# The second cross-attention without its turns: exponentials in the layout of x, head sums by a mask product

**Profile.** One profiled execution on the slowest core, in us unless ns is written; L12 is line 12 of the kernel. 1 busy time (PEld: TensorE's weight loads), 2 busy tenths in 40 slices (PEclk: granted clock), 3 DMA queues, 4 the chain that ended last, 5 costly groups with the idle time before them and its releaser, 6 DMA issues. The chain is left out here.

```text
span 1518.4 us, 29972 instructions
## 1 busy us (share of the span) xinstructions
PE 1193.6 (79%) x8231; PEld 932.5 (61%) x8231; DVE 1017.2 (67%) x2648; ACT 765.9 (50%) x1833; POOL 733.9 (48%) x735
## 2 busy tenths in 40 slices
PE   4689999999999977600059665687999999989997
PEld 3466666666666666600059623455887888877885
DVE  7988888888788748699977687885433333333338
ACT  4678778777788732277745342111333333333331
POOL 3688788887888830000046362001355554544540
PEclk8999999999999986555579896557999999999998
DMA  7355445554455421240000003205669798999977
GB/s 248 119 169 161 131 152 165 167 161 143 140 161 167 149 79 62 81 155 0 0 1 0 0 1 123 74 2 205 167 115 266 165 230 262 276 263 273 274 161 277
DMA packets 92026, 218.06 MB, mean 144 GB/s; under 512 B 15200, under 2 KB 15456, under 8 KB 87328
## 3 DMA queue, kind: packets, MB, share of 16 engines
q1 hardware_dynamic: 73440, 172.17, 33.1%
q0 software_dynamic: 18496, 44.78, 15.0%
HBM read 125.29 MB, written 91.62 MB: 143 GB/s over the span
## 5 line engine op out<-in xcount | busy, mean ns | idle before, releaser
L1686 POOL DMA_INDIRECT xg<-normed,token_of x79 | 77.6, 982 | 236.1 <-DVE slot_weight L2149 114.7
L2130 DVE TENSOR_TENSOR xt_lo<-bank,xt_hi 128x512 fp32r<-128x512 f32 x89 | 61.6, 692 | 176.1 <-ACT xt_hi L1937 176.1
L1693 POOL DMA_INDIRECT routed<-out_sb,comb x79 | 125.4, 1588 | 74.6 <-DMA routed<-out_sb,comb 54.4
L595 POOL TENSOR_TENSOR folded<-eq 128x256 f32<-128x256 f32 x128 | 118.1, 923 | 87.6 <-ACT eq L554 87.2
L1803 PE MATMUL bank<-ring_hi,xt_hi 128*128 (+1 forms) x356 | 149.3, 419 | 10.4 <-SPq L1623 8.5
L1803 PE MATMUL bank<-ring_hi,xt_lo 128*128 (+1 forms) x356 | 141.9, 398 | 0.0
L1803 PE MATMUL bank<-ring_lo,xt_hi 128*128 (+1 forms) x356 | 140.7, 395 | 0.0
L1919 ACT ACTIVATE silu<-bank 128x256 f32<-128x256 f32 x95 | 36.6, 385 | 197.3 <-PE bank L1803 197.3
L601 POOL TENSOR_TENSOR pq_sb<-eq,rq 128x512 f32<-128x512 f32 x128 | 135.2, 1057 | 0.0
L687 DVE TENSOR_REDUCE nmax<-bank 128x1 f32<-128x512 f32 x128 | 88.1, 688 | 64.3 <-PE bank L445 61.9
L1221 PE MATMUL bank<-pre,y 128*128 128x128 f32 x128 | 17.9, 285 | 142.3 <-DVE y L1280 142.3
(11 more groups left out here) (346 smaller groups left out, 3511.8 us busy)
## 6 DMA issues: line engine op xcount, KB each, us to landing
ring_hi<-w_hi SPq DMA_DIRECT2D x18, 1536.0 KB, 7.7
ring_lo<-w_lo SPq DMA_DIRECT2D x18, 1536.0 KB, 12.9
w_hi<-piece_hi SPq DMA_DIRECT2D x96, 256.0 KB, 2.1
w_lo<-piece_lo SPq DMA_DIRECT2D x96, 256.0 KB, 2.4
piece<-in_wgu SPq DMA_DIRECT2D x64, 256.0 KB, 3.6
routed<-zeros SPq DMA_DIRECT2D x34, 256.0 KB, 3.1
piece<-in_wd SPq DMA_DIRECT2D x32, 256.0 KB, 3.0
comb<-routed SPq DMA_DIRECT2D x32, 256.0 KB, 4.7
```

The lines of the kernel that those rows point to most:

```text
L595: nc.gpsimd.tensor_tensor(folded[:, (s - 1) % 2, :, :], e[:, :, 0:D // 2], e[:, :, D // 2:D], ALU.add).then_inc(half_summed, 1)
L1686: G.indirect_dma_start(xg[:, j % 4, :], None, normed, bass.IndirectOffsetOnAxis(index, 0)).then_inc(xg_loaded[j % 4], 16)
L1693: G.indirect_dma_start(routed[a % 2], bass.IndirectOffsetOnAxis(row_to[:, a:a + 1], 0), out_sb[:, a % 3, :], None, compute_op=ALU.add).the ...
```

**Timings so far.**

| what | value |
|---|---|
| time, median of 3 runs (lowest to highest) | 1522.35 us (1519.39 to 1527.14) |
| the profiled execution: its time, its span | 1520.37 us, 1518.4 us |
| the block: offset of the norm (L1420) starts; first instruction of the next block (L1618) | 859.03; 934.79 us |
| granted TensorE clock at 860-880, 880-890, 890-900, 900-910, 910-920, 920-930 us | 0.72, 0.92, 0.91, 1.00, 0.83, 0.63 |
| VectorE busy at 880-890 and 900-910 us | 8.91, 8.84 of 10 us |
| TensorE (matmuls) busy at 880-890 and 900-910 us | 6.84, 5.86 of 10 us |
| TensorE busy at 840-860 us (block before), clock | 12.97 of 20 us, 0.94 |
| TensorE busy at 950-960 and 960-970 us (block after), clock | 7.07 and 7.76 of 10 us, 0.50 |
| VectorE per tile: maxima, subtraction, sums, inverse | 0.68, 0.63, 0.29, 0.54 us |
| VectorE per tile: update, bn_stats, bn_aggr, copy of the moments | 0.74, 0.69, 0.17, 0.15 us |
| ScalarE per tile: norm, exponentials, copy from PSUM | 0.80, 0.63, 0.60 us |
| the last update starts; the last step of ln_rstd starts | 929.68; 934.13 us |

**Reference program.**

```python
def _L1_xattn_ref(q, k, v):
    EMB_DIM = 64
    HEADS = 8
    B, C, N = q.shape
    H = HEADS
    dh = C // H
    qh = q.transpose(0, 2, 1).reshape(B, N, H, dh)
    kh = k.transpose(0, 2, 1).reshape(B, N, H, dh)
    vh = v.transpose(0, 2, 1).reshape(B, N, H, dh)
    qh = jax.nn.softmax(qh, axis=3)
    kh = jax.nn.softmax(kh, axis=1)
    kvs = jnp.einsum('bnhd,bnhe->bhde', kh, vh)
    out = jnp.einsum('bnhd,bhde->bnhe', qh, kvs)
    return out.transpose(0, 2, 3, 1).reshape(B, C, N)

x = x + jnp.tanh(g_xattn[1]) * _L1_xattn_ref(_layernorm(x, axis=-1), ctx_4096, ctx_4096)
```

**Change tried.** The exponentials are taken in the layout of x, straight from x with the norm as scale and bias, and no maximum is subtracted. A product with the block-diagonal mask of ones (8x8 blocks) gives each row its head's sum; the product with keys and values takes the plain exponentials. ScalarE forms the inverse of the sums as exp(-ln(sum)), and VectorE multiplies the product by it before the update. GpSimd keeps one small copy per tile.

```diff
-            y2c, q2, e2, p2, qT = (rc(n, [P, 2, N]) for n in ("y2c", "q2", "e2", "p2", "qT"))
+            e2, inv, logs2, shares = (rc(n, [P, 2, N]) for n in ("e2", "inv", "logs2", "shares"))
...
                 @block.tensor
...
-                    def turn(k, place):
...
-                    def back(k, place):
...
+                    def group_sums(k, place):
+                        at_least(pe, exp_rdy, k + 1)
+                        at_least(pe, log_rdy, k - 1)
+                        nc.tensor.matmul(psum[place][:, :], kv_mask, e2[:, place, :], start=True, stop=True).then_inc(sum_rdy, 1)
 
                     def product(k, place):
-                        at_least(pe, qT_rdy, k + 1)
+                        at_least(pe, exp_rdy, k + 1)
                         at_least(pe, kvf_rdy, k + 1)
-                        at_least(pe, x_rdy, k - 1)
-                        nc.tensor.matmul(psum[4 + place][:, :], kvf[:, place, :], qT[:, place, :],
+                        at_least(pe, share_rdy, k - 1)
+                        nc.tensor.matmul(psum[4 + place][:, :], kvf[:, place, :], e2[:, place, :],
                                          start=True, stop=True).then_inc(o_rdy, 1)
 
-                    staged(nc.tensor, ((back, 3), (turn, 0), (product, 3)), DEPTH)
+                    staged(nc.tensor, ((group_sums, 0), (product, 0)), DEPTH)
...
                 @block.scalar
                 def _(act):
+                    nc.scalar.preload_act_table_set("natural_log_exp_and_others")
                     at_least(act, offset_ready, 1)
...
                     def exps(k, place):
-                        at_least(act, sub_rdy, k + 1)
-                        at_least(act, p_rdy, k - 1)
-                        nc.scalar.activation(e2[:, place, :], q2[:, place, :], ACT.Exp).then_inc(exp_rdy, 1)
...
+                        at_least(act, sum_rdy, k - 1)
                         at_least(act, o_rdy, k - 1)
+                        nc.scalar.activation(e2[:, place, :], at(x_all, k), ACT.Exp, bias=at(offset, k),
+                                             scale=at(rstd, k)).then_inc(exp_rdy, 1)
+
+                    def logarithms(k, place):
+                        at_least(act, sum_rdy, k + 1)
+                        at_least(act, inv_rdy, k - 1)
+                        nc.scalar.activation(logs2[:, place, :], psum[place][:, :], ACT.Ln).then_inc(log_rdy, 1)
+
+                    def inverses(k, place):
+                        at_least(act, log_rdy, k + 1)
+                        at_least(act, share_rdy, k - 1)
+                        nc.scalar.activation(inv[:, place, :], logs2[:, place, :], ACT.Exp, scale=-1.0).then_inc(inv_rdy, 1)
+
+                    staged(nc.scalar, ((logarithms, 1), (exps, 0), (inverses, 1)), DEPTH)
...
-                    staged(nc.gpsimd, ((probs, 2), (halve, 1), (quarter, 1), (keys_values, 2)), DEPTH)
+                    staged(nc.gpsimd, ((keys_values, 0),), DEPTH)
...
                 @block.vector
...
+                    def share(k, place):
+                        at_least(dve, o_rdy, k + 1)
+                        at_least(dve, inv_rdy, k + 1)
+                        at_least(dve, x_rdy, k - 1)
+                        V.tensor_tensor(shares[:, place, :], psum[4 + place][:, :], inv[:, place, :], ALU.mult).then_inc(share_rdy, 1)
+
                     def update(k, place):
-                        at_least(dve, o_rdy, k + 1)
-                        V.scalar_tensor_tensor(out=at(x_all, k), in0=psum[4 + place][:, :],
-                                               scalar=tanh_g[:, 1:2], in1=at(x_all, k),
+                        at_least(dve, share_rdy, k + 1)
+                        V.scalar_tensor_tensor(out=at(x_all, k), in0=shares[:, place, :], scalar=tanh_g[:, 1:2], in1=at(x_all, k),
                                                op0=ALU.mult, op1=ALU.add).then_inc(x_rdy, 1)
...
-                    staged(nc.vector, ((sums_, 2), (row_maxima, 1), (inverse, 2), (shift, 1), (update, 4), (rows.second, 5),
-                                       (rows.first, 4), (rows.third, 5)),
-                           DEPTH, own, 2 * 3)
+                    staged(nc.vector, ((rows.second, 3), (share, 1), (rows.third, 3), (rows.first, 2), (update, 1)), DEPTH, own, 2)
```

More of the change, by code:

```diff
@@ L1317, in rc @@
                 return R.enter_context(nc.sbuf_tensor(name, shape, f32))
-            NG = N // DH1
-            y2c, q2, e2, p2, qT = (rc(n, [P, 2, N]) for n in ("y2c", "q2", "e2", "p2", "qT"))
+            e2, inv, logs2, shares = (rc(n, [P, 2, N]) for n in ("e2", "inv", "logs2", "shares"))
             offset = rc("offset", [P, T])
-            half_sums, quarter_sums = rc("half_sums", [P, 2, NG, DH1 // 2]), rc("quarter_sums", [P, 2, NG, DH1 // 4])
-            mx2, su2, rc2 = (rc(n, [P, 2, NG]) for n in ("mx2", "su2", "rc2"))
             kvf = rc("kvf", [P, 2, P])
-            names = ("c2_y", "c2_yT", "c2_sub", "c2_exp", "c2_rcp", "c2_p", "c2_pT", "c2_qT", "c2_o", "c2_kv", "c2_x")
-            y_rdy, y_trn, sub_rdy, exp_rdy, rcp_rdy, p_rdy, p_trn, qT_rdy, o_rdy, kvf_rdy, x_rdy = (sem(n) for n in names)
-            offset_ready, halved, quartered = Again(mt_done, 1), Again(ct_done, T), Again(ct_copied, T)
+            names = ("c2_exp", "c2_sum", "c2_log", "c2_inv", "c2_share", "c2_o", "c2_kv", "c2_x")
+            exp_rdy, sum_rdy, log_rdy, inv_rdy, share_rdy, o_rdy, kvf_rdy, x_rdy = (sem(n) for n in names)
+            offset_ready = Again(mt_done, 1)
             DEPTH = 5
[L1330 to L1334, removed]
             with nc.Block() as block:
@@ L1373, in exps @@
                     def exps(k, place):
-                        at_least(act, sub_rdy, k + 1)
-                        at_least(act, p_rdy, k - 1)
-                        nc.scalar.activation(e2[:, place, :], q2[:, place, :], ACT.Exp).then_inc(exp_rdy, 1)
-                    def copy(k, place):
-                        at_least(act, p_trn, k + 1)
-                        at_least(act, o_rdy, k - 1)
-                        nc.scalar.activation(qT[:, place, :], psum[2 + place][:, :], ACT.Copy).then_inc(qT_rdy, 1)
@@ L1383, in _ @@
-                    staged(nc.scalar, ((norm, 0), (copy, 3), (exps, 1)), DEPTH)
+                        at_least(act, sum_rdy, k - 1)
+                        at_least(act, o_rdy, k - 1)
+                        nc.scalar.activation(e2[:, place, :], at(x_all, k), ACT.Exp, bias=at(offset, k),
[4 more added lines that the diff above has]
+                        nc.scalar.activation(logs2[:, place, :], psum[place][:, :], ACT.Ln).then_inc(log_rdy, 1)
@@ L1416, in _ @@
                     V = nc.vector
-                    maxima, totals = [], []
                     rows = RowStats("c2", x_rdy)
@@ L1425, in update @@
-                        V.scalar_tensor_tensor(out=at(x_all, k), in0=psum[4 + place][:, :],
-                                               scalar=tanh_g[:, 1:2], in1=at(x_all, k),
+                        at_least(dve, share_rdy, k + 1)
+                        V.scalar_tensor_tensor(out=at(x_all, k), in0=shares[:, place, :], scalar=tanh_g[:, 1:2], in1=at(x_all, k),
                                                op0=ALU.mult, op1=ALU.add).then_inc(x_rdy, 1)
-                    def row_maxima(k, place):
-                        at_least(dve, y_trn, k + 1)
-                        maxima.append(own.mark(V.tensor_reduce(mx2[:, place, :], grouped(psum[place][:, :]), AX, ALU.max)))
```

**Predicted.** VectorE was taken to bound the old block. At 2.7 us a tile, 43 us for 16 tiles, 11 filling and emptying, 4 clock and 1 table gave about 59 us, 17 less: 1505 us, 8 times in 10 between 1498 and 1514.

**Outcome.** Faster: a run takes 1.4% less time than it did.

The changed kernel takes 1501.66 us (median of 4 runs, 1499.97 to 1504.45) against 1523.3 us (1519.39 to 1527.14) for the kernel before; the ratio is 0.986, 95% interval 0.983 to 0.989. The profiled execution took 1504.45 us with a span of 1502.5 us.

The account below looks back on a forecast made before the run.

Parts of the forecast that it names:

- VectorE bounds the old block: Second cross-attention's block before: VectorE's eight steps add up to 3.89 us a tile, updates stand 3.87 us apart.
- In the new block the loop of exponentials, sums and logarithm is the longest: New block, ScalarE and TensorE: 0.80, 1.10 and 0.60 make 2.50 us a tile, taken as 2.7 for gaps.
- Filling and emptying go from 14 to 11 us: Ends of the block: near 11 us against 14 before, as one tile's chain has fewer steps.
- TensorE's clock costs 4 us: Start of the new block: half clock after idling, 4.14 us a tile for 3 tiles, 4 us more.
- The way to a slower kernel: New block: half clock throughout, TensorE takes 66 us, kernel 1526 us; held unlikely, chance of slower 0.02.
- 1 us for ScalarE's table: New block: ScalarE's table adds 1 us to the block's time.
- 43 us for 16 paces: New block's tiles: at 2.7 us a tile, 16 tiles go from 62 to 43 us.
- the block's gain reaches the end in full: After the block: no DMA in it that the next block waits for, so the kernel loses the block's 17 us.

Follow-up runs that it names:

- 52.56 us: Changed kernel with the eight turns a tile put back on TensorE as pure load, results unread: 1499.92 us against 1518.53 us, ratio 0.9877.

**Why the prediction was right, and where it was not.**

**The main cause.** The block of the second cross-attention fell from 75.76 to 51.14 us because a shorter circle now sets the pace. A circle here is a chain of steps that leads from one tile's step to the same step of the next tile. The old one ran over GpSimd and VectorE (head sums, maxima, inverse, then GpSimd's product, or in every second tile the subtraction and ScalarE's exponentials) and was closed at 3.87 to 4.03 us; the new one runs over ScalarE and TensorE (logarithm, exponentials, sums) and is closed at 2.51 to 2.59 us. The shorter pace gives 16.4 of the 24.6 us, the difference from the first to the last update; the other 8.2 us are filling and emptying. Two parts were needed. With the maxima and the subtraction taken out of the old kernel alone, the block was 63.58 us, held by GpSimd's part of the circle at 3.3 us a tile. With those two steps put back into the new kernel as mere load, their results unused, it was 61.82 us, held by a full VectorE at 3.25 us. So either alone, less work on VectorE or a chain without GpSimd's sums, brings about half.

**"VectorE bounds the old block": this step failed.** The prediction added eight durations to 3.89 us, found two updates 3.87 us apart, and took the match for proof. It was chance. VectorE waited 12.3 us in the block for GpSimd's quarter sums, 5.9 of it in the first three tiles, where it had neither updates nor row statistics to do and the pace was 3.87 us all the same; its steps overlap, so 3.9 us of durations fill only about 3.5 us of time (3.87 less a wait of 0.41, or 3.95 less 0.48). Moving the inverse ahead of the maxima, with the list of VectorE's steps unchanged, made the old kernel slower (1528.43 against 1522.12 us), since two circles through VectorE run in parallel and the one through the subtraction grew to 4.38 us.

**"In the new block the loop of exponentials, sums and logarithm is the longest": right.** It was priced at 2.50 us and given 2.7 with gaps; the trace shows 2.51 to 2.59, as exponentials to sums 0.94, sums to logarithm 1.15 and logarithm to exponentials 0.50 in one tile. Without the multiplication by the inverse sums the pace stayed at 2.57 us. With the exponentials issued ahead of the logarithm, the same work ran at 1.99 us a tile and the kernel took 1488.92 us, against 1518.53 for the kernel before in the same set of runs.

**"Filling and emptying go from 14 to 11 us": too small a gain.** Before the first and after the last update the old block spent 15.2 + 5.1 us, the new one 6.9 + 5.2. That is 8.2 us less. The prediction's figures leave room for 16 paces where only 15 lie between the first update and the last; cut like the measured ones, they are 17.9 us before and 14.7 after, with the table's 1 us, or 3.2 us less. The old first tile crossed turn, maxima, subtraction, exponentials, three sums, inverse, product, turn, copy and product before its update, and then the update stood behind steps of later tiles in VectorE's order: the first product with keys and values ended at 871.09 us, the update started at 874.20.

**"TensorE's clock costs 4 us": too much.** The granted clock was 0.50 (1.2 GHz) at 860 to 866 us, after TensorE had been idle for 8.2 us, 0.83 in the next 6 us, and 1.00 from 872 to 908 us. The first sums took 2.07 us, the third 1.12; the first two updates are 3.75 us apart, the next ones 2.5 to 2.6, so about 1.2 us of pace were lost, and the first sums cost about 1 us more in the filling. With the multiplication by the inverse sums left out, the clock was back sooner and the first two updates stood 2.63 us apart, so this cost differs between executions. The Trainium skill, "TensorE: Matmul & The Clock Gate", What's actually happening, says that the default state is the throttled one and that activity releases it; the trace agrees, at 0.50 after the idle time and 1.00 under load. The way to a slower kernel, half clock throughout, did not come about.

**"1 us for ScalarE's table": right.** The load took 1.28 us at the start of the block, and the first exponentials began 1.08 us after `offset` was done. The Trainium skill, "ScalarE: Activation LUTs", What ACT_TABLE_LOAD costs, gives 1283 ns for the load, which this trace agrees with, and a further drain of about 1380 ns, which does not show here: the exponentials started 0.02 us after the load's end.

**The sum, and why the time came out near it.** Predicted were 43 us for 16 paces, 11 for filling and emptying, 4 for the clock and 1 for the table, 59 us for the block; measured, 39.1 us from first to last update and 12.1 around it, 51.1. So the block gained 24.6 us, not 17. Of the 8 us between, about 2.6 are the pace (15 of 2.7 us against 15 of 2.53, the clock's loss taken out), 2.8 the clock and 2.6 the filling and emptying. The kernel gained 21.6 us by the medians (17 to 26 by the interval of the ratio) and 15.9 by the two profiled spans. In these two, 1.8 us went ahead of the block, where the code is the same, and 6.9 behind it. Of the 4.9 us between the first gather and the end, 3.9 stand as TensorE's longer waits for expert weights (8.5 us before, 12.4 after). The prediction took it for granted that the block's gain reaches the end in full; that it fell 3.3 us beside the time, where it was 8 beside the block, is partly luck.

Is the loss behind the block a price of the change? The runs leave it open. In the traces the part behind the block does not simply follow the block's length: with the block at 42.37 us (exponentials first) it took 584.5 us, with 80.59 us 583.2, with 75.76 us 583.6, with 63.58, 61.82 and 52.56 us 587.3, 588.4 and 586.8, and in the changed kernel 590.5. TensorE's waits for expert weights lie between 8.5 and 13.6 us in these traces with no order by the block's length either, so much of it can be the scatter of single executions; each kernel has one trace. But by the medians every one of the five kernels with a shorter block gained less than its block did, by 2.1 to 4.6 us (3.0 in the changed kernel). Each figure is near the noise, and all five measure against the same single trace of before, so a small price of a shorter block is neither shown nor excluded.

**What to carry to other kernels.**

Durations that add up to the pace don't show that an engine is full: look for its waits, and follow one tile from start to start until the same step comes again; the circle without a gap sets the pace. Engines that run their steps in a fixed order close such circles, so a change of order alone can be worth as much as a change of work: here 0.6 us a tile. A rewrite that moves work off the busiest engine pays only as far as the next circle lets it.

**What the runs showed of the hardware.**

- Two float32 products of 512 columns in a row take 1.02 us each by their rows at full clock, but start 0.86 us apart, and eight 128-column turns fit into 0.88 us between them. A product that stands alone is recorded with 1.10 to 1.12 us.
- VectorE's 128x512 steps without a wait start 0.59 to 0.65 us apart at durations of 0.68 to 0.74 us.
- A step that waits for the one right ahead of it on VectorE starts later: the subtraction came 0.76 us after the start of the maxima (0.63 us long), where independent neighbours of 0.68 us come after 0.60.
- In the old kernel without maxima, VectorE's copy of two moments a row, 0.16 us elsewhere, took 0.62 and 0.55 us, and 0.54 to 0.63 in 12 of its 16 tiles. Both times shown it ended with GpSimd's halving (892.29 and 892.26 us; 895.69 and 895.66). What held it no run here tested.

```profile
891.53 0.73 POOL L1396 TENSOR_TENSOR half_sums<-e 128x256 f32<-128x256 f32 x1
891.67 0.62 DVE L809 TENSOR_SCALAR mv<-moments 128x2 f32 x1
...
894.93 0.73 POOL L1396 TENSOR_TENSOR half_sums<-e 128x256 f32<-128x256 f32 x1
...
895.14 0.55 DVE L809 TENSOR_SCALAR mv<-moments 128x2 f32 x1
```
